# A four-layer transformer kernel: when the products with the values of the heads of 64 are issued

**Trace summary.** The page is one execution under the profiler, slowest core; times in us unless marked ns, Lnnn a source line. Parts: engine busy times, 40 slices in busy tenths (PEclk is TensorE's granted clock), DMA queues, the critical chain, the costliest instruction groups (busy, mean ns, idle before and its releaser), DMA issues.

```text
span 749.4 us, 24360 instructions
## 1 busy us (share of the span) xinstructions
PE 705.2 (94%) x10134; PEld 582.7 (78%) x10134; DVE 508.0 (68%) x817; ACT 436.1 (58%) x942; POOL 374.1 (50%) x590
## 2 busy tenths in 40 slices
PE   8899989899999999999999999999999978999877
PEld 7777767688788788787888888887888866777666
DVE  4899967587887977777454546455545556889682
ACT  3767676656535535636547455546456456677754
POOL 5467548999999999798111301110111304343322
PEclk9999999999999999999999999999999999999999
DMA  8400300000000030000002000000000000000000
GB/s 316 188 3 3 115 2 1 2 2 2 2 2 2 2 115 2 2 2 2 2 14 102 2 2 2 2 2 2 2 2 2 3 1 2 3 2 3 2 9 22
DMA packets 5676, 17.73 MB, mean 24 GB/s; under 512 B 1473, under 2 KB 3777, under 8 KB 4801
## 3 DMA queue, kind: packets, MB, share of 16 engines
q1 hardware_dynamic: 5568, 16.18, 5.8%
HBM read 15.65 MB, written 0.52 MB: 22 GB/s over the span
## 4 chain that ended last, share of the span: by engine, by line
PE 78%; DVE 13%; POOL 4%; issue 3%; ACT 2%; DMA 0%; POOLq 0%; ACTq 0%; DVEq 0%
PE ps L1229 9%; PE ps L1415 9%; PE ps L1347 8%; PE ps L1348 7%; PE ps L1391 7%; PE ps L1258 7%; DVE top L1022 6%; PE ps L1214 5%; PE ps L1195 5%; PE ps L1204 4%; DVE shifted L1035 4%; PE ps L1281 4%; PE ps L1294 3%; PE ps L1244 3%; PE ps L1372 3%
## 5 line engine op out<-in xcount | busy, mean ns | idle before, releaser
L806 ACT ACTIVATE probsT<-ps 128x512 f32<-128x512 f32 x216 | 121.8, 597 | 238.9 <-PE ps L1258 235.3
L1022 DVE TENSOR_REDUCE top<-ps 128x8 f32<-128x1024 f32 x128 | 156.4, 1222 | 36.5 <-PE ps L1195 26.1
L648 POOL TENSOR_TENSOR var_eps<-mean_var,epsilon 128x2 f32<-128x2 f32 x47 | 9.6, 204 | 280.3 <-DVE mean_var L967 280.3
L1035 DVE TENSOR_TENSOR shifted<-ps,top 128x1024 f32<-128x1024 f32 (+1 forms) x128 | 141.0, 1101 | 4.4
L723 POOL TENSOR_TENSOR qk<-unrotated,small_sb 128x512 f32<-128x512 f32 x64 | 103.3, 1633 | 14.5 <-ACT unrotated L887 14.1
L1229 PEld LDWEIGHTS ps<-v,probsT 128*64 128x64 f32 x2048 | 65.2, 137 | 35.8 <-issue 19.1
L1258 PE MATMUL ps<-small_sb,shifted 64*128 64x64 f32 x2048 | 89.7, 227 | 2.5 <-DVE mod_sum L994 1.4
L1258 PEld LDWEIGHTS ps<-small_sb,shifted 64*128 64x128 f32 x2048 | 75.8, 139 | 14.6 <-issue 4.0
L1114 DVE TENSOR_TENSOR xs<-ps,xs 128x256 f32<-128x256 f32 x48 | 20.2, 421 | 93.3 <-PE ps L1415 67.7
L1347 PE MATMUL ps<-hT,wide_w 128*128 128x256 f32 x256 | 81.6, 400 | 0.2 <-ACT probsT L806 0.2
L729 POOL TENSOR_TENSOR qk<-by_cos,qk 128x512 f32<-128x512 f32 x64 | 81.7, 1297 | 0.0
(11 more groups left out here) (132 smaller groups left out, 1320.1 us busy)
## 6 DMA issues: line engine op xcount, KB each, us to landing
wide_w<-weights_dram SPq DMA_DIRECT2D x4, 2048.0 KB, 9.0
w_sb<-weights_dram SPq DMA_DIRECT2D x3, 512.0 KB, 13.0
wide_w<-mod_w_dram SPq DMA_DIRECT2D x1, 1408.0 KB, 10.0
small_sb<-small_dram SPq DMA_DIRECT2D x1, 1233.5 KB, 7.0
w_sb<-weights_dram SPq DMA_DIRECT2D x4, 256.0 KB, 11.7
w_sb<-weights_dram SPq DMA_DIRECT2D x1, 768.0 KB, 14.4
xs<-x_dram SPq DMA_DIRECT2D x4, 128.0 KB, 3.3
out_dram<-xs SPq DMA_DIRECT2D x4, 128.0 KB, 1.8
```

Source lines behind the costliest of these rows:

```text
L806: nc.scalar.activation(probsT[PROBS_AT[n]][:, :, HALF * half:HALF * half + HALF], ring(("turned", n, half)).rearrange("p (j n) -> p j n", ...
L1022: nc.vector.tensor_reduce(top[k % 2][:].rearrange("p (h b) -> p h b", h=banks), score_blocks(n), AX.X, ALU.max, negate=True).then_inc(top_ ...
L1035: nc.vector.tensor_tensor(shifted[k % 2][:, 0:some * each, :].rearrange("p (h b) m -> p h b m", b=each), score_blocks(n)[:, 0:some], top[k ...
```

**Timings so far.**

| | before |
|---|---|
| median of 3 runs (lowest to highest) | 751.47 us (748.84 to 751.54) |
| the profiled execution's own time | 751.4 us |
| its span | 749.4 us |
| TensorE busy (share of the span) | 705.2 us (94%) |
| VectorE busy | 508.0 us (68%) |
| ScalarE busy | 436.1 us (58%) |
| GpSimd busy | 374.1 us (50%) |
| chain that ended last, TensorE's share | 78% |

**Reference program.**

```python
# layer 1; layer 2 is the same without _rope, layers 0 and 3 have DH = 8
q = _rope(_heads(xq @ wq), sq, cq)
k = _rope(_heads(k), sk, ck)
sim = jnp.einsum('bhnd,bhmd->bhnm', q, k) * DH ** (-0.5)
a = jax.nn.softmax(sim, axis=-1)
o = jnp.einsum('bhnm,bhmd->bhnd', a, v)
o = o.transpose(0, 2, 1, 3).reshape(xq.shape[0], xq.shape[1], MID)
x = o @ wo + bo + x
# MLP
h = jax.nn.gelu(ffn_in @ ff_w1 + ff_b1, approximate=False)
x = h @ ff_w2 + ff_b2 + x
```

**Patch.** In wide slots the products with the values are no longer issued for one quad in every slot: slot n issues none where quad n-2 is the first or third of its item, and those of quads n-3 and n-2, one behind the other, where it is the second or fourth. VectorE divides both at the start of such a slot. Plain quads are transposed back in that same slot; rope quads in slot n of quad n-3, between the scores and the transposes of the shifted scores, and now as eight blocks of 64 rows instead of four of 128, into two banks. The output projection of a rope item falls one slot later. Around it the order of MLP and output work in narrow slots is rearranged, the rule of which narrow slots share the subtraction between VectorE and ScalarE is another, the slots of the last three MLP items are moved and one of them is split in two, the last norm is finished on VectorE, and the idle matmuls at the start are fewer. `ring_places` follows the new order.

```diff
@@ -96,19 +96,31 @@
-    return FIRST[i] + (QUADS + 1 if is_wide(i) else QUADS + 3)
-
-
-
-
-TAIL_NORM = {ITEMS - 3: SLOTS + 1, ITEMS - 2: SLOTS + 2, ITEMS - 1: SLOTS + 5}
-TAIL_UP = {ITEMS - 3: SLOTS + 3, ITEMS - 2: SLOTS + 4, ITEMS - 1: SLOTS + 5}
-TAIL_GELU = {ITEMS - 3: SLOTS + 3, ITEMS - 2: SLOTS + 5, ITEMS - 1: SLOTS + 5}
-TAIL_DOWN = {ITEMS - 3: SLOTS + 5, ITEMS - 2: SLOTS + 6, ITEMS - 1: SLOTS + 6}
+    return FIRST[i] + (QUADS + 3 if is_narrow(i) else QUADS + 2 if is_rope(i) else QUADS + 1)
+
+
+
+
+TAIL_NORM = {ITEMS - 3: SLOTS - 2, ITEMS - 2: SLOTS + 2, ITEMS - 1: SLOTS + 5}
+TAIL_UP = {ITEMS - 3: SLOTS, ITEMS - 2: SLOTS + 3, ITEMS - 1: SLOTS + 5}
+TAIL_GELU = {ITEMS - 3: SLOTS + 2, ITEMS - 2: SLOTS + 4, ITEMS - 1: SLOTS + 5}
+TAIL_DOWN = {ITEMS - 3: SLOTS + 4, ITEMS - 2: SLOTS + 6, ITEMS - 1: SLOTS + 6}
+
+SPLIT = ITEMS - 3
+
+
+def mlp_slot(i):
+    return attention_out_slot(i - PAIRS) + (3 if GLU[layer_of(i)] else 2)
+
+
+def among_narrow(i):
+
+
+    return is_mlp(i) and i not in TAIL_UP and layer_of(i) >= 2 and {mlp_slot(i) - 1, mlp_slot(i) + 1} <= set(NARROW_NO)
 
 
 def up_slot(i):
-    return TAIL_UP.get(i, attention_out_slot(i - PAIRS) + (3 if GLU[layer_of(i)] else 2))
+    return TAIL_UP.get(i, mlp_slot(i) + among_narrow(i))
 
 
 def down_slot(i):
...
@@ -171,12 +183,19 @@
 
 def shared(n):
 
-    return n in NARROW_NO and not ups_at(n - 1)
+    return n in NARROW_NO and not gelus_at(n - 1) and n - 2 not in WIDE_NO
 
 
 def back_early(n):
 
-    return n in PLAIN_NO and n + 2 in PLAIN_NO
+    return n in PLAIN_NO
+
+
+def products_at(n):
+
+    if n - 2 not in WIDE_NO or QUAD[n - 2][1] % 2 == 0:
+        return []
+    return [n - 3, n - 2]
 
 
 def ups_at(n):
...
@@ -195,6 +214,14 @@
 
 def outs_at(n):
     return [i for i in ATT_ITEMS if out_slot(i) == n]
+
+
+def results_at(n):
+
+    early = [i for i in downs_at(n) if among_narrow(i)]
+    late = [i for i in downs_at(n) if i not in early]
+
+    return early + (late + outs_at(n) if n in NARROW_NO else outs_at(n) + late)
 
 
...
@@ -225,7 +252,7 @@
 BANKS, SCORE, RING_AT = 8, 0, 4
 PLAIN_SLOTS = sorted(PLAIN_NO)
 LENT, LENT_AT, BACK_AT = (2, 3), PLAIN_SLOTS[0], PLAIN_SLOTS[-1]
-BACK_NO = numbered((n, half) for n in WIDE_SLOTS for half in range(2 if n in PLAIN_NO else 1))
+BACK_NO = numbered((n, half) for n in WIDE_SLOTS for half in range(2))
 
 
 
...
@@ -276,6 +318,9 @@
         if n == BACK_AT:
             for r in LENT:
                 free[r] = never
+        if n - 3 in ROPE_NO:
+            for half in range(2):
+                place(("back", n - 3, half))
         if n - 1 in QUAD:
             pe = max(pe, shifted)
             place(("turned", n - 1, 0))
@@ -285,9 +330,10 @@
             probs[n - 1] = act
         for i in back8_at(n):
             place(("back8", i))
-        if back_early(n - 2):
-            for half in range(2):
-                place(("back", n - 2, half))
+        for m in products_at(n):
+            if back_early(m):
+                for half in range(2):
+                    place(("back", m, half))
         for i in early_norms_at(n):
             place(("norm", i))
         if pair_end(n - 2):
@@ -301,6 +347,8 @@
             place(("ctx_norm", CTX_NORM_AT[n]))
         if n in CTX_PROJ_AT:
             place(("ctx_proj", CTX_PROJ_AT[n]))
+        if n >= SLOTS and pair_end(n - 3):
+            place(("o8", n - 3))
         for i in norms_at(n):
             place(("norm", i))
         for m in wide_qk_at(n):
@@ -308,26 +356,28 @@
             place(("qk", m, 1))
             if m in ROPE_NO:
                 dve += 1.4
+        for i in results_at(n):
+            if among_narrow(i):
+                place(("out", i))
+        for i in ups_at(n):
+            if among_narrow(i):
+                place_up(n, i)
         for i in narrow_qk_at(n):
             place(("qk8", i))
-        if n - 2 in WIDE_NO and not back_early(n - 2):
-            for half in range(2 if n - 2 in PLAIN_NO else 1):
-                place(("back", n - 2, half))
-        if pair_end(n - 3):
+        if n < SLOTS and pair_end(n - 3):
             place(("o8", n - 3))
         for i, part in wide_v_at(n):
             place(("v", i, part))
         for i in narrow_v_at(n):
             place(("v8", i))
-        for i in outs_at(n) + downs_at(n):
-            place(("out", i))
+        for i in results_at(n):
+            if not among_narrow(i):
+                place(("out", i))
+        if up_slot(SPLIT) + 2 == n:
+            place(("up", SPLIT, 1), among=[r for r in range(BANKS) if r != places["up", SPLIT, 0][0][0]])
         for i in ups_at(n):
-            if n in QUAD:
-                act += TABLES
-            for u in range(F if i in GLU_MLP else 2):
-                place(("up", i, u))
-            if n in QUAD:
-                act += TABLES
+            if not among_narrow(i):
+                place_up(n, i)
     return places
 
 
...
@@ -728,6 +781,15 @@
                     pool.wait_ge(by_cos_ready, 2 * k + j + 1)
                     nc.gpsimd.tensor_tensor(qk[c][:, j, :], by_cos[u][:, j, :], qk[c][:, j, :], op).then_inc(rotated_ready, 1)
 
+            def late_rotation(n):
+
+                return n in NARROW_NO and n + 1 in WIDE_NO
+
+            def rotate_all(n):
+                for m in wide_qk_at(n):
+                    if m in ROPE_NO:
+                        rotate(m)
+
             def mask_k(i):
                 e = NARROW_ITEM[i]
                 pool.wait_ge(k8_ready, e + 1)
@@ -749,9 +811,8 @@
             nc.gpsimd.tensor_tensor(rstd[0][:], var_eps[0][:], minus_half[:], ALU.pow).then_inc(rstd_ready, 1)
             pool.wait_ge(small_loaded, 16)
             for n in range(START, END):
-                for m in wide_qk_at(n):
-                    if m in ROPE_NO:
-                        rotate(m)
+                if not late_rotation(n):
+                    rotate_all(n)
                 for i in narrow_qk_at(n):
                     mask_k(i)
...
@@ -824,13 +887,9 @@
                 act.wait_ge(back_turned, WIDE_NO[n] + 1)
                 if q == 0:
                     wait_oT(e)
-                if n in PLAIN_NO:
-                    for half in range(2):
-                        dst = oT[e % 2][:, 2 * q:2 * q + 2, :].rearrange("p g (b h n) -> p h (g b) n", b=NB, n=HALF)[:, half]
-                        nc.scalar.copy(dst, ring(("back", n, half))[:, 0:W].rearrange("p (j n) -> p j n", n=HALF)
-                                       ).then_inc(oT_ready, 1)
-                else:
-                    nc.scalar.copy(oT[e % 2][:, 2 * q:2 * q + 2, :], ring(("back", n, 0)).rearrange("p (g c) -> p g c", g=2)
+                for half in range(2):
+                    dst = oT[e % 2][:, 2 * q:2 * q + 2, :].rearrange("p g (b h n) -> p h (g b) n", b=NB, n=HALF)[:, half]
+                    nc.scalar.copy(dst, ring(("back", n, half))[:, 0:W].rearrange("p (j n) -> p j n", n=HALF)
                                    ).then_inc(oT_ready, 1)
 
             def gelu(i):
@@ -915,6 +974,8 @@
                                ring(("v", i, part)).rearrange("p (h d) -> p h d", d=HALF)).then_inc(v64_ready, 1)
 
             for n in range(START, END):
+                if n - 3 in ROPE_NO:
+                    take_back(n - 3)
                 if n - 1 in QUAD:
                     exponents(n - 1, 0)
                 for i in back8_at(n):
@@ -924,8 +985,9 @@
                     shift_last(n)
                 if n - 1 in QUAD:
                     exponents(n - 1, 1)
-                if back_early(n - 2):
-                    take_back(n - 2)
+                for m in products_at(n):
+                    if back_early(m):
+                        take_back(m)
                 for i in early_norms_at(n):
                     modulate(i)
                 if pair_end(n - 2) and n - 2 != LAST:
@@ -942,14 +1004,16 @@
                     modulate(i)
                 for m in wide_qk_at(n):
                     take_qk(m)
+                for i in gelus_at(n):
+                    if among_narrow(i):
+                        gelu(i)
                 for i in narrow_qk_at(n):
                     take_qk8(i)
-                if n - 2 in WIDE_NO and not back_early(n - 2):
-                    take_back(n - 2)
                 for i, part in wide_v_at(n):
                     take_v(i, part)
                 for i in gelus_at(n):
-                    gelu(i)
+                    if not among_narrow(i):
+                        gelu(i)
 
         @block.vector
         def _(dve):
...
@@ -1115,30 +1182,36 @@
                                         ALU.add).then_inc(x_ready, 1)
 
             nc.vector.memset(still[:], 0.0).then_inc(still_ready, 1)
+            def multiply_all_by_cos(n):
+                for m in wide_qk_at(n):
+                    if m in ROPE_NO:
+                        multiply_by_cos(m)
+
             for i in range(PAIRS):
                 take_stats(i)
                 if i == 0:
```

(122 more changed lines are left out.)

**Estimate beforehand.** TensorE was taken to bound the kernel where the change acts. Gains of 6.7 (pairs), 2.9 (transposes back), 1.6 (plain turns) and 2 us (tail), gross 13, less 2 for waits, net 11, gave 740.5 us, range 731 to 751.

**Effect.** New time over old: 1.0218, so slower.

| | before | after |
|---|---|---|
| median (runs of the same comparison) | 751.5 us (748.84 to 752.54, 4 runs) | 768.32 us (766.92 to 769.16, 4 runs) |
| ratio, with its 95% interval | | 1.0218 (1.02 to 1.0236) |
| span of the profiled execution | 749.4 us | 766.6 us |

What follows compares the result with a forecast made beforehand.

Steps and rivals of the forecast that it cites:

- the term for waits: Rope slots: turns and projections wait for VectorE's divisions and ScalarE's copies, as two quads' products fill four PSUM banks; 2 us off.
- The gain of the pairs: Wide slots: issuing two quads' products together saves one tile-shape change of about 0.21 us per pair, 32 pairs, 6.7 us.
- Transposes back in blocks of 64 rows: Rope heads turned back as eight 64x64 blocks take 0.35 us instead of 0.44, 0.09 us 32 times, 2.9 us.
- The tail: Rearranged end of the kernel, where TensorE is busy 21.28 of 29 us: 2 us allowed as gain.
- The rival that was named: 16 rope pair slots wait 1 us each, GpSimd delays scores 0.5 us a slot: 32 us lost, near 770; slower: 0.10.

**Why the prediction was wrong.**

The prediction was 740.5 us with a range of 731 to 751 us; the kernel took 768.3 where the kernel before took 751.5. The prediction summed 13 us of gains on TensorE and took 2 us off for waits.

**The step that failed** was the term for waits, "I take 2 us off for such waits". Two quads' products were seen to fill the four ring banks of the rope stage, and the turns and projections behind them were expected to wait; but the waits were sized by guess, not by where each pair lies, and the one that came stands inside the pair. Main cause of the slowdown: 13 of the 16 second quads of the rope stage were given a bank that the first quad of their pair still held, and waited for its division, 1.03 to 1.92 us each, 17.4 us in all. In 11 of them the function that deals out banks had put the first quad on banks 5 and 6 of a ring of 4 to 7, which leaves no two neighbours free. With nothing changed but that rope pairs begin at bank 4 or 6, three of these waits were left and the kernel took 752.4 us instead of 768.3.

**The gain of the pairs, 6.7 us,** was taken as 0.21 us at each of 32. Where two quads really run behind each other, 64 products take 2.02 us against 2.16 for two times 32: 0.14 us, and the 13 broken pairs have none of it. What an unbroken pair saves is given back: in plain slots by a longer turn before the projections (0.59 against 0.49 us) and by short waits for banks that the exponents still hold, which comes to 0.26 us of net loss a pair in slots 72 to 76; in the midst of the rope stage it comes out even (83.22 against 83.31 us for twelve slots), as the turns wait 1.0 us for divisions there instead of 0.2. With every product single and the rest of the change kept, the kernel took 743.2 us, 8.5 less than before. Rope pairs under the bank rule on top of that made it 748.1, with three waits of 1.04 us left; plain pairs on top of both made it 752.4, 4.3 more. Plain pairs without rope pairs made it 753.3, but there three of their second quads had to wait for the first, 3.2 us together. The Trainium skill, "TensorEngine Tiling (Array Packing)", section Key Properties, says that a change of tiling mode drains the engine. The trace agrees that a change of shape has a price (1.08 us for 32 products whose columns come to 0.87, and 0.14 us saved where two groups follow each other). What the prediction missed is that taking one change of shape out of the order puts another neighbour behind the transposes, which then pay more.

**Transposes back in blocks of 64 rows, 2.9 us:** right in size. Over slots 36 to 60 they take 10.50 us before and 8.35 with all products single, 0.09 us a quad, as forecast. The blocks are 64 rows by 128 columns, by the `64*128` of their lines, and not 64x64 as the prediction has it; their time was read rightly.

**The tail, 2 us gained:** missed in the changed kernel. From the last scores to the end it takes 27.2 us, 24.8 before, with the granted clock at 0.96 instead of 1.00 from 720 us on. With all products single it takes 25.6 us at a granted clock of 1.00, so the rearranged tail gains nothing there either. What did gain after slot 96 was the stretch before the tail, slots 96 to 104: 42.5 us against 44.4.

**The rival that was named** came to 770 us, near the measured time, by waits for banks of 1 us a pair slot and by GpSimd holding up the scores. The first half was nearly the size of what happened (17.4 us where 16 were named), though not because four banks are too few. The second half did not happen: GpSimd waited more for its input (29.3 us against 14.1). That its total comes within 2 us of the measured time is luck: the 16 us of its second half are missing, and of the 13 us of gains that it set against them under 1 is left, as the kernel is 16.8 us slower with 17.4 us of waits.

Open: which of the other edits gave the 8.5 us of the kernel with all products single. Its rope stage took 237.2 us against 245.1, and the shorter transposes account for 2.9 us of that; slot 96 to the end took 144.4 against 147.4. Open too is how much the clock, which differs between executions of one kernel, adds to the price of plain pairs: 4.3 us were measured beside unbroken rope pairs, and 10.1 beside single rope products, where the three waits make 3.2 us and one stretch at a lower clock 2.3 in the trace.

**What to carry to other kernels.**

Before two results that each need neighbouring banks are issued together, print which banks each gets and what holds them: a first pair in the middle of a small ring leaves no second one, and a rule for where pairs begin took away ten of thirteen such waits here. Print them again after every edit, as the dealing out moves with it. A price read off one change of tile shape is a price of the order of neighbours: after reordering, look at what now stands beside what. And where an engine is busy without a gap, a regrouping can gain only that price and can lose every wait that it makes, so time each part of such a change by itself.

**What the hardware showed that was not expected.**

A wait of TensorE can cost more than its length. With rope pairs on unbroken banks and plain products single TensorE waited 2.92 us; in the 4 us up to 150 us, most of which this wait fills, it was busy for 1.62. In the next 5 us the granted clock was 0.50, that is 1.2 GHz, and 16 matmuls took 3.71 us from start to next start, where the same 16 take 1.88 in the kernel before. The Trainium skill, "TensorE: Matmul & The Clock Gate", Part 1, calls the throttled clock the default that activity releases; the rows agree, as the granted clock of the 5 us after these is 0.89 again. Not every wait does this: in 180 to 240 us of the changed kernel, with two gaps of 1.9 us and two of 1.1 among its work, the granted clock was 1.00.
